# Moving the gate pieces ahead of the softmax and the value pieces behind it in a gated slot attention kernel

## The chip, the cores and the metric

The kernel runs on the 8 cores of one Trainium2 chip. The four batches are shared by pairs of cores: both cores of a pair do the attention of their batch, and each stores one half of the tokens at the end. The metric is the device time of the slowest core in microseconds; the median of three runs of the kernel before is 319.03 us (318.88 to 319.12).

## The reference

One decoder layer with a layer norm behind each of three parts: a gated slot attention over 256 tokens with 16 heads, a mixture that picks an expert by the token's id, and a mixture of feed-forward experts that picks two by a router. Only the attention matters here:

```
q, k, v, w = silu(conv4(h @ Wq)), silu(conv4(h @ Wk)), silu(conv4(h @ Wv)), silu(conv4(h @ Ww))
w = w / norm(w)
g = log_sigmoid(h @ Wf1 @ Wf2);  beta = sigmoid(h @ Wb);  gate = h @ Wg1 @ Wg2 + bg2
for each token t:                       # per head, 128 slots
    Sk = Sk * exp(g_t) + k_t (beta_t w_t)'
    a  = softmax(q_t Sk / sqrt(128))
    Sv = Sv * exp(g_t) + (beta_t w_t) v_t'
    o_t = a Sv
out = (o / rms(o) * norm_w * sigmoid(gate)) @ Wo
```

`conv4` is a causal convolution over four tokens, one weight per channel and tap. `exp(g_t)` is simply the sigmoid of the decay projection.

## The kernel before

**Groups.** The 16 heads are done in four groups of four (`body(h, ...)`, h = 0 to 3). The recurrence over 256 tokens is replaced by eight levels of doubling: level l joins a left block of 2^(l-1) tokens to the right block beside it. The decays of a level are kept as products over the right block (`p_of`) and the left block (`q_of`), made from level to level by GpSimd (`update`, lines 1426 to 1458) and ScalarE (`keep`, line 975). The logits of a level go through TensorE (`a_level`, `t_level`, `s_level`, lines 624 to 669), VectorE (`mask`, `scale`, lines 1173 to 1197) and GpSimd's additions into `s_t` (line 1468).

**One group on TensorE** (lines 611 to 782) runs in this order: the eight levels of the logits; transposes of the values (`values`, line 567); transposes of the logits (line 692); transposes of the probabilities behind the exponentials (line 701); the diagonal products (line 710); the W loop over the levels in the order 2, 3, 4, 5, 1, 6, 7, 8, counted k = 1 to 8 (lines 715 to 751), which turns probabilities into weights between tokens; the sums for the next group's diagonal (`diagonal`); the outputs (lines 760 to 768); the product with Wo of the group before; and the transposes of the normed outputs (line 781).

**Pieces.** The projections of the next group are cut into twelve pieces of two heads each and put by hand between these steps. Pieces 0 and 1 are w, 2 and 3 the keys, 4 and 5 the queries, 6 and 7 the values, 8 and 9 the decay gate, 10 and 11 the output gate. A piece goes to one of two PSUM banks, `J[i % 2]`, and so waits until its forerunner in that bank has been read (`pe_piece`, lines 488 to 513). A piece of the first eight is read by ScalarE (`act_tap`, line 866: the tap of the newest token) and then by VectorE (`dve_taps`, line 1101: three taps for each of two heads, six instructions). Behind its two pieces ScalarE does a silu in place (`act_silu`, line 874); the gate pieces are read by sigmoids (`act_sigmoid`, line 879).

**Where they stand.** TensorE does pieces 1 to 5 in levels 1 to 5, piece 6 behind level 8, piece 7 behind the transposes of the logits, piece 8 behind the diagonal products, piece 9 behind k=1, pieces 10 and 11 behind k=4 together with the sums of the squares of w (`w_norms`). ScalarE reads piece 7 behind the probabilities, then does the four silus, the square of w, the four sigmoids and the logarithms (`act_gates`, `act_logs`, lines 898 to 913), with three loads of its function table on the way: silu, sigmoid, logarithm and exponential. VectorE does the taps of piece 5 partly in level 6 and partly behind the last addition, those of piece 6 around its copy of the probabilities, and those of piece 7 behind that; then come the row sums, the copies of the diagonal (line 1251) and of each level k (line 1263) into `wd_t`.

**What waits for what in the W loop.** The matmuls of level k go to bank `TP[k % 2]` and wait for VectorE's copy of level k-2:

```
                pe.wait_ge(aps, 8 * h + k)
                if k <= 2:
                    pe.wait_ge(mxs, 2 * h + 2)
                else:
                    pe.wait_ge(wps, 8 * h + k - 1)
```

`aps` counts GpSimd's products of probabilities and decays (line 1488), `wps` VectorE's copies, the diagonal's among them. The eighth level is copied by ScalarE (line 1055). The values come into the group's outputs only, through `vc_t`.

**Queues.** All loads are issued by SyncE; a weight kind of the group after next is loaded when its two pieces are done (`load_kind`, line 421). The first group's own pieces are made ahead of the loop in another order (`FIRST`), which the change leaves as it is; its silu of the values stands in its level 5 (line 1035).

Of the kernel before, what the change touches and what calls it, by code (L numbers as in the profile page):

```python
# [45 lines left out]
TAPS = 4  # L46
# [29 lines left out]
PIECES = 12  # L76
HC = N // 2
# [33 lines left out]
def build(nc, a):  # L111
# [307 lines left out]
    def _(sp):  # L419
# [41 lines left out]
        def body(h, par, n, last, ahead):  # L461
            if not last:
                sp.wait_ge(wbs, h + 1)
                load_beta(h + 1)
            if ahead:
                for which in range(6):
                    sp.wait_ge(proj, PIECES * (h + 1) + 2 * which + 2)
                    load_kind(h + 2, which)

            if h == G - 2:  # L470
                sp.wait_ge(proj, PIECES * G)
                sp.wait_ge(sgd, 4 * G)
                sp.dma_start(wts[:, 0:X_COLS], a["w_mix"]).then_inc(d_tail[2], 16)
                sp.dma_start(tok, a["tokens"].to_broadcast([P, T])).then_inc(d_tail[0], 16)
            if not last and h > 0:
                sp.wait_ge(wo_d, h)
                load_wo(h + 1)
# [10 lines left out]
    def pe_piece(pe, h, i, bank=None):  # L488
        which, half = i // 2, i % 2
        pe.wait_ge(d_w[which], 16 * (h + 1))  # L490
        if bank is not None:
            pe.wait_ge(e_f1s, 2)
        elif i < 2:
            if h > 0:
                pe.wait_ge(sgd, 4 * h)
            if h == 1:
                pe.wait_ge(cvt, 3 * HP * (CONV_PIECES - 1 + i))
        elif i < CONV_PIECES + 2:
            pe.wait_ge(cvt, 3 * HP * (CONV_PIECES * h + i - 1))
        else:  # L500
            pe.wait_ge(sgd, 4 * h + i - CONV_PIECES - 1)
# [15 lines left out]
    def _(pe):  # L517
# [49 lines left out]
        def values(h, par):  # L567
            pe.wait_ge(sil, 4 * h + 4)
            pe.wait_ge(ams, 7 * h + 7)
            for i in range(NBLK):  # L570
                mm = nc.tensor.transpose(MP[i // 4][:, i % 4 * P:(i % 4 + 1) * P],
                                         pt(par, T_V)[:, i * P:(i + 1) * P], ident)
            mm.then_inc(vts, 1)
# [37 lines left out]
        def body(h, par, n, last, ahead):  # L611
# [7 lines left out]
            def wo_pieces():  # L619
                pe.wait_ge(sgd, 4 * (h + 1) if last else 4 * (h + 2))  # L620
                wo_product(h - 1, TP[1] if last else J[1])
# [50 lines left out]
            for l in range(1, LEVELS + 1):  # L672
# [9 lines left out]
                if l < LEVELS - 2:  # L682
                    piece(l)

            piece(LEVELS - 2)

            values(h, par)
# [7 lines left out]
            piece(LEVELS - 1)  # L695

            pe.wait_ge(vcs, 2 * h + 2)
# [15 lines left out]
            piece(2 * T_G)  # L713

            for k, l in enumerate(W_ORDER, 1):
# [29 lines left out]
                if k == 1:  # L745
                    piece(2 * T_G + 1)
                if k == 4:
                    piece(2 * T_S)
                    piece(2 * T_S + 1)
                    if not last:  # L750
                        w_norms(h + 1)
# [4 lines left out]

            pe.wait_ge(wps, 8 * h + 8)
# [140 lines left out]
    def act_gates(act, h, par):  # L898
        act_silu(act, h, par, T_W)
        act_square(act, h, par)  # L900
        act_silu(act, h, par, T_K)
        act_silu(act, h, par, T_Q)
        act_silu(act, h, par, T_V)
        for i in range(CONV_PIECES, PIECES):
            act_sigmoid(act, h, par, i)


    def act_logs(act, h):
        act.wait_ge(ssq, h + 1)
        if h > 0:  # L910
            nc.scalar.preload_act_table_set("natural_log_exp_and_others")
        for half in range(2):
            nc.scalar.activation(w2_t[:, half * HC:(half + 1) * HC], MP[half][:, :], ACT.Ln, bias=eps6).then_inc(lnr, 1)

# [12 lines left out]
    def _(act):  # L927
# [43 lines left out]
        def body(h, par, n, last, ahead):  # L971
# [49 lines left out]
            for l in range(1, LEVELS + 1):  # L1021
# [12 lines left out]
                if is_first(h) and l == LEVELS - 3:  # L1034
                    act_silu(act, 0, 0, T_V)
                if is_first(h) and l == LEVELS - 2:
                    nc.scalar.preload_act_table_set("natural_log_exp_and_others")

            if not last:
                act_tap(act, h + 1, nxt, LEVELS - 2)  # L1040
            act_values(act, h)

            for i in range(NBLK):
                if i % 4 == 0:
                    act.wait_ge(nmxs, 2 * h + i // 4 + 1)
                nc.scalar.activation(a_n[:, i * P:(i + 1) * P], TP[i // 4][:, i % 4 * P:(i % 4 + 1) * P], ACT.Exp,
                                     bias=nmx[:, i:i + 1], scale=SCALE).then_inc(exs, 1)
            act.wait_ge(at_d, 2 * h + 2)
            nc.scalar.activation(a_t[:, HC:], MP[1][:, :], ACT.Copy).then_inc(ats[1], 1)  # L1049
            if not last:  # L1050
                act_tap(act, h + 1, nxt, LEVELS - 1)
                act_gates(act, h + 1, nxt)
                act_logs(act, h + 1)
# [64 lines left out]
    def _(dve):  # L1118
# [50 lines left out]
        def body(h, par, n, last, ahead):  # L1169
# [29 lines left out]
            for l in range(1, LEVELS + 1):  # L1199
# [3 lines left out]
                if l < LEVELS - 2 and not last:  # L1203
                    dve_taps(dve, h + 1, nxt, l - 1)
                elif l == LEVELS - 2 and not last:
                    dve_taps(dve, h + 1, nxt, l - 1, (1,))
# [8 lines left out]
            if not last:  # L1215
                dve_taps(dve, h + 1, nxt, CONV_PIECES - 3, range(2, TAPS))

# [8 lines left out]
            if not last:  # L1226
                dve_taps(dve, h + 1, nxt, CONV_PIECES - 2, (1,))
            dve.wait_ge(at_d, 2 * h + 1)
            nc.vector.tensor_copy(a_t[:, 0:HC], MP[0][:, :]).then_inc(ats[0], 1)
            if not last:  # L1230
                dve_taps(dve, h + 1, nxt, CONV_PIECES - 2, range(2, TAPS))
                dve_taps(dve, h + 1, nxt, CONV_PIECES - 1)
# [26 lines left out]
            for k, l in enumerate(W_ORDER[:-1], 1):  # L1259
# [7 lines left out]
                if k == 4 and not last:  # L1267
                    qk1_product(h + 1, nxt)
            if not last:
# [315 lines left out]
```

## Time and profile before

| | |
|---|---|
| median of three runs | 319.03 us (318.88 to 319.12) |
| profiled execution, its own time | 318.02 us |
| span of the profiled core, the slowest | 315.9 us |
| spans of all cores | 313.2 to 315.9 us |
| TensorE matmuls, weight loads | 290.8 us (92%), 253.4 us (80%) |
| VectorE, ScalarE, GpSimd | 221.9 us (70%), 192.7 us (61%), 159.6 us (51%) |
| mean granted clock of TensorE on that core | 0.976 |

The profile is of one execution on the slowest core. A row of a timeline merges instructions of one line that follow each other; its time runs from the start of the first to the end of the last, and neighbours overlap, so that the cost of a group of instructions is read from its start to the start of the next. A wait is printed as idle time with what ended it. The granted clock is 1.00 for 2.4 GHz.

### The profile page before, as it was taken

The page shows a single profiled execution, that of the slowest core. Times are in us where ns is not written, and L with a number is a line of the kernel's source. Part 1 is how long each engine was busy: PE and PEld are TensorE (multiplying, and loading weights), DVE is VectorE, ACT ScalarE, POOL GpSimd, SP SyncE. Part 2 cuts the span into 40 slices and gives each one's busy share as a digit, 9 for nine tenths or more (in the row PEclk, how much of TensorE's full clock was granted, in tenths as well). Part 3 has the DMA queues.
Part 4 walks back from the last instruction along what each step waited for, and adds up shares of the span by engine and source line. Part 5 has one row for each costly group of instructions (what it writes and reads, how often), then busy time and mean ns, then how long its engine had stood idle before and what let it go on. Part 6 is the DMA issues. An engine that isn't in the chain of part 4 may idle for free. (4 is left out here: it accounts for less than half of the span.)

```text
span 315.9 us, 5456 instructions; the slowest of 8 cores (313.2 to 315.9 us)
## 1 busy us (share of the span) xinstructions
PE 290.8 (92%) x1984; PEld 253.4 (80%) x1984; DVE 221.9 (70%) x440; ACT 192.7 (61%) x360; POOL 159.6 (51%) x140
## 2 busy tenths in 40 slices
PE   6999899999988999999899999989989897999694
PEld 5676788988957899897789998968978697788592
DVE  1586698989838898895669989956745654546462
ACT  1388989859666994595588846954894401213060
POOL 0215299555556984174788831747899372000000
PEclk9899999999999999999999999999999899999879
DMA  7957731202111221021030000017420000000000
GB/s 174 322 106 259 238 131 64 62 11 67 35 53 50 66 70 66 11 91 33 2 133 3 0 3 0 0 39 275 115 86 2 0 2 2 0 0 0 2 1 17
DMA packets 6250, 20.46 MB, mean 65 GB/s; under 512 B 832, under 2 KB 1232, under 8 KB 5968
## 3 DMA queue, kind: packets, MB, share of 16 engines
q1 hardware_dynamic: 6224, 20.12, 20.5%
q8 instruction: 16, 0.26, 0.3%
q14 instruction: 10, 0.08, 0.1%
HBM read 19.97 MB, written 0.15 MB: 64 GB/s over the span
## 5 line engine op out<-in xcount | busy, mean ns | idle before, releaser
L1112 DVE SCALAR_TENSOR_TENSOR pre<-j,taps_t,pre 128x255 f32<-128x255 f32 (+2 forms) x192 | 77.9, 473 | 15.1 <-ACT pre L871 15.1
L508 PE MATMUL j<-x_t,wts 128*128 128x256 f32 x256 | 62.2, 387 | 4.6 <-DVE pre L1112 2.5
L508 PEld LDWEIGHTS j<-x_t,wts 128*128 128x128 f32 x256 | 47.3, 192 | 14.1 <-issue 8.5
L1488 POOL TENSOR_TENSOR ap_t<-a_t,lev 128x512 f32<-128x512 f32 x28 | 36.2, 1307 | 40.6 <-ACT a_t L1049 24.9
L1468 POOL TENSOR_TENSOR s_t<-s_t,tm_t 128x512 f32<-128x512 f32 x28 | 35.9, 1283 | 19.4 <-DVE tm_t L1196 19.1
L871 ACT ACTIVATE pre<-j,taps_t 128x256 f32<-128x256 f32 x64 | 26.7, 470 | 21.8 <-PE j L508 21.8
L1263 DVE COPY_PREDICATED wd_t<-msk,t 128x512 f32<-128x512 uint8 (+1 forms) x28 | 24.9, 890 | 17.0 <-PE t L548 7.9
L738 PEld LDWEIGHTS t<-ap_t,lev 128*128 128x128 f32 x256 | 30.4, 195 | 1.9 <-issue 1.6
L738 PE MATMUL t<-ap_t,lev 128*128 128x64 f32 x256 | 30.3, 276 | 1.2 <-DVE wd_t L1263 1.2
L667 PE MATMUL s<-am_t,rt_t 128*128 128x128 f32 x224 | 29.9, 278 | 1.4 <-issue 0.6
L667 PEld LDWEIGHTS s<-am_t,rt_t 128*128 128x128 f32 x224 | 27.2, 192 | 2.6 <-issue 1.0
L1196 DVE TENSOR_TENSOR tm_t<-s,lev 128x512 f32<-128x512 f32 x28 | 19.3, 691 | 12.9 <-PE s L667 12.9
L1501 POOL TENSOR_TENSOR sm<-sm 128x2 f32<-128x2 f32 (+1 forms) x3 | 2.0, 654 | 48.8 <-DVE sm L1314 48.8
L631 PEld LDWEIGHTS m<-pre,ap_t 128*128 128x128 f32 x192 | 24.6, 191 | 1.3 <-issue 0.5
L631 PE MATMUL m<-pre,ap_t 128*128 128x128 f32 x192 | 25.4, 275 | 0.0
L1445 POOL TENSOR_TENSOR lev<-lev 128x512 f32<-128x512 f32 x20 | 24.7, 1234 | 0.0
L1437 POOL TENSOR_TENSOR lev<-lev 128x512 f32<-128x512 f32 x20 | 22.7, 1137 | 3.5 <-ACT lev L982 3.5
L1007 ACT ACTIVATE rt_t<-t 128x512 f32<-128x512 f32 x28 | 16.4, 585 | 9.7 <-PE t L647 9.7
L1015 ACT ACTIVATE a_t<-lev 128x512 f32<-128x512 f32 x24 | 15.4, 641 | 4.2 <-POOL lev L1445 2.7
L1179 DVE TENSOR_TENSOR am_t<-m,cst 128x512 f32<-128x512 f32 x24 | 16.4, 682 | 1.0 <-PE m L631 1.0
L934 ACT ACTIVATE ap_t<-pre 128x512 f32<-128x512 f32 x24 | 15.1, 630 | 2.3 <-PE m L631 2.3
L876 ACT ACTIVATE pre<-pre 128x1024 f32<-128x1024 f32 x16 | 16.2, 1048 | 0.1
(187 smaller groups left out, 557.4 us busy)
## 6 DMA issues: line engine op xcount, KB each, us to landing
wts<-in_w_proj SPq DMA_DIRECT2D x16, 512.0 KB, 4.4
wts<-in_w_mix SPq DMA_DIRECT2D x1, 2259.0 KB, 10.1
wts<-in_w_low SPq DMA_DIRECT2D x8, 256.0 KB, 2.8
beta_b<-beta_scratch SPq DMA_DIRECT2D x4, 512.0 KB, 5.5
wo_t<-in_w_o SPq DMA_DIRECT2D x4, 512.0 KB, 5.5
pre<-in_w_ctx SPq DMA_DIRECT2D x1, 1024.0 KB, 7.0
cst<-in_consts SPq DMA_DIRECT2D x1, 576.0 KB, 10.7
og_t<-in_masks SPq DMA_DIRECT2D x1, 288.0 KB, 9.6
```

Source lines behind the costliest of these rows:

```text
L508: mm = nc.tensor.matmul(out, wts[:, o:o + P], x_t[:, c * T:(c + 1) * T], start=(c == 0), stop=(c == DC - 1))
L631: mm = nc.tensor.matmul(out[:, b * P:(b + 1) * P], left_stationary(keys, kl_t, b, l), right_of_batch(queries, b, l), start=True, stop=True)
L667: mm = nc.tensor.matmul(out[:, b * P:(b + 1) * P], buf(rt_t, l)[:, b * P:(b + 1) * P], buf(am_t, l)[:, b * P:(b + 1) * P], start=True, sto ...
L738: mm = nc.tensor.matmul(out[:, i * w2:(i + 1) * w2], q_of(par, l)[:, i * P:(i + 1) * P], ap[:, i * w2:(i + 1) * w2], start=True, stop=True)
L871: nc.scalar.activation(pt(par, which)[:, s * T:(s + 1) * T], J[i % 2][:, j * T:(j + 1) * T], ACT.Copy, scale=tap_col(h, s, which, TAPS - 1 ...
L1112: nc.vector.scalar_tensor_tensor(y[:, n:T], J[i % 2][:, j * T:(j + 1) * T - n], tap_col(h, s, which, TAPS - 1 - n), y[:, n:T], ALU.mult, A ...
L1196: nc.vector.tensor_tensor(compact(buf(tm_t, l), l), compact(SP_[l % 2][:, :], l), decay, ALU.mult).then_inc(sms, 1)
L1263: nc.vector.copy_predicated(right(wd_t[rows, :], l), compact(msk[rows, (l - 1) * HALF:l * HALF], l), compact(TP[k % 2][rows, :], l)).then_ ...
L1437: nc.gpsimd.tensor_tensor(halves(p_of(par, l), u)[:, :, 1, :], hp[:, :, 1, :], hp[:, :, 0, u - 1:u].to_broadcast([P, N // (2 * u), u]), AL ...
L1445: nc.gpsimd.tensor_tensor(halves(q_of(par, l), u)[:, :, 0, :], halves(qv, u)[:, :, 0, :], hp[:, :, 1, u - 1:u].to_broadcast([P, N // (2 * ...
L1468: nc.gpsimd.tensor_tensor(dst, dst, src, ALU.add).then_inc(sas, 1)
L1488: nc.gpsimd.tensor_tensor(compact(ap_t[:, k % APS * HALF:(k % APS + 1) * HALF], l), right(a_t[:, :], l), factor, ALU.mult).then_inc(aps, 1)
```

## The change

The pieces get an order of their own, 0 to 5, then 8 to 11, then 6 and 7. TensorE does the gate pieces 8 and 9 in levels 6 and 7, 10 and 11 behind level 8, the value piece 6 behind the transposes of the logits, 7 behind the diagonal products, and nothing more in the W loop but the value transposes behind k=2. ScalarE does the four sigmoids between the levels and the exponentials, with two table loads around them. The silu of a group's values is done in that group, behind the softmax, instead of in the group before. VectorE does all six taps of pieces 5 and 6 in one place each, and those of piece 7 behind the copy of k=5. SyncE loads the kinds in the new order.

```
+ORDER = (0, 1, 2, 3, 4, 5, 8, 9, 10, 11, 6, 7)
+def kind_done(which):
+    return max(ORDER.index(2 * which), ORDER.index(2 * which + 1)) + 1
...
-                for which in range(6):
-                    sp.wait_ge(proj, PIECES * (h + 1) + 2 * which + 2)
+                for which in sorted(range(6), key=kind_done):
+                    sp.wait_ge(proj, PIECES * (h + 1) + kind_done(which))
                     load_kind(h + 2, which)
...
         elif i < 2:
             if h > 0:
-                pe.wait_ge(sgd, 4 * h)
-            if h == 1:
-                pe.wait_ge(cvt, 3 * HP * (CONV_PIECES - 1 + i))
+                pe.wait_ge(cvt, 3 * HP * (CONV_PIECES * h - 1 + i))
+        elif i < 6 or h == 0:
+            pe.wait_ge(cvt, 3 * HP * (CONV_PIECES * h + i - 1))
+        elif i < CONV_PIECES:
+            pe.wait_ge(sgd, 4 * h + i - 3)
         elif i < CONV_PIECES + 2:
-            pe.wait_ge(cvt, 3 * HP * (CONV_PIECES * h + i - 1))
+            pe.wait_ge(cvt, 3 * HP * (CONV_PIECES * h + i - 3))
...
         def values(h, par):
             pe.wait_ge(sil, 4 * h + 4)
-            pe.wait_ge(ams, 7 * h + 7)
...
             def wo_pieces():
-                pe.wait_ge(sgd, 4 * (h + 1) if last else 4 * (h + 2))
+                if not last:
+                    pe.wait_ge(cvt, 3 * HP * CONV_PIECES * (h + 2))
...
-                if l < LEVELS - 2:
-                    piece(l)
-
-            piece(LEVELS - 2)
-
-            values(h, par)
+                if l < LEVELS:
+                    piece(ORDER[l])
+
+            piece(ORDER[LEVELS])
+            piece(ORDER[LEVELS + 1])
+
             pe.wait_ge(rts, 7 * h + 7)
...
-            piece(LEVELS - 1)
-
-            pe.wait_ge(vcs, 2 * h + 2)
+            piece(2 * T_V)
+
+            pe.wait_ge(ams, 7 * h + 7)
...
             mm.then_inc(w_d, 1)
-            piece(2 * T_G)
+            piece(2 * T_V + 1)
...
-                if k == 1:
-                    piece(2 * T_G + 1)
-                if k == 4:
-                    piece(2 * T_S)
-                    piece(2 * T_S + 1)
-                    if not last:
-                        w_norms(h + 1)
+                if k == 2:
+                    values(h, par)
+                if k == 4 and not last:
+                    pe.wait_ge(vcs, 2 * h + 2)
+                    w_norms(h + 1)
...
+            pe.wait_ge(vcs, 2 * h + 2)
             pe.wait_ge(wps, 8 * h + 8)
...
     def act_logs(act, h):
         act.wait_ge(ssq, h + 1)
-        if h > 0:
-            nc.scalar.preload_act_table_set("natural_log_exp_and_others")
...
-                if is_first(h) and l == LEVELS - 3:
-                    act_silu(act, 0, 0, T_V)
-                if is_first(h) and l == LEVELS - 2:
-                    nc.scalar.preload_act_table_set("natural_log_exp_and_others")

             if not last:
-                act_tap(act, h + 1, nxt, LEVELS - 2)
-            act_values(act, h)
+                nc.scalar.preload_act_table_set("sigmoid_and_others")
+                for i in range(CONV_PIECES, PIECES):
+                    act_sigmoid(act, h + 1, nxt, i, ORDER.index(i))
+                nc.scalar.preload_act_table_set("natural_log_exp_and_others")
...
+            if not last:
+                act_tap(act, h + 1, nxt, 2 * T_V, ORDER.index(2 * T_V))
             act.wait_ge(at_d, 2 * h + 2)
             nc.scalar.activation(a_t[:, HC:], MP[1][:, :], ACT.Copy).then_inc(ats[1], 1)
+            nc.scalar.preload_act_table_set("silu_and_others")
+            act_silu(act, h, par, T_V)
             if not last:
-                act_tap(act, h + 1, nxt, LEVELS - 1)
-                act_gates(act, h + 1, nxt)
+                act_silu(act, h + 1, nxt, T_W)
+                act_square(act, h + 1, nxt)
+                act_silu(act, h + 1, nxt, T_K)
+            act_values(act, h)
+            if not last:
+                act_silu(act, h + 1, nxt, T_Q)
+                act_tap(act, h + 1, nxt, 2 * T_V + 1, ORDER.index(2 * T_V + 1))
+            nc.scalar.preload_act_table_set("natural_log_exp_and_others")
+            if not last:
                 act_logs(act, h + 1)
...
-                if l < LEVELS - 2 and not last:
+                if l < LEVELS - 1 and not last:
                     dve_taps(dve, h + 1, nxt, l - 1)
-                elif l == LEVELS - 2 and not last:
-                    dve_taps(dve, h + 1, nxt, l - 1, (1,))
...
-            if not last:
-                dve_taps(dve, h + 1, nxt, CONV_PIECES - 3, range(2, TAPS))
...
-            if not last:
-                dve_taps(dve, h + 1, nxt, CONV_PIECES - 2, (1,))
             dve.wait_ge(at_d, 2 * h + 1)
             nc.vector.tensor_copy(a_t[:, 0:HC], MP[0][:, :]).then_inc(ats[0], 1)
             if not last:
-                dve_taps(dve, h + 1, nxt, CONV_PIECES - 2, range(2, TAPS))
-                dve_taps(dve, h + 1, nxt, CONV_PIECES - 1)
+                dve_taps(dve, h + 1, nxt, 2 * T_V)
...
                 if k == 4 and not last:
                     qk1_product(h + 1, nxt)
+                if k == 5 and not last:
+                    dve_taps(dve, h + 1, nxt, 2 * T_V + 1)
```

## Rows read from the trace of the kernel before

**Rows 1.** The page: busy time, share of the span and instructions.

```profile
PE 290.8 (92%) x1984; PEld 253.4 (80%) x1984; DVE 221.9 (70%) x440; ACT 192.7 (61%) x360; POOL 159.6 (51%) x140
```

**Rows 2.** Waits of TensorE, first group, 62.7 to 94.9: total, times, longest.

```profile
PE s L667 <- DVE am_t L1183: 0.5, 1, 0.5
PE t L738 <- DVE wd_t L1263: 0.4, 1, 0.4
PE j L508 <- DVE pre L1112: 0.3, 1, 0.3
```

**Rows 3.** Timeline of TensorE, second group: start, time, instruction, idle before.

```profile
125.06 2.15 PE L667 MATMUL s<-am_t,rt_t 128*128 128x128 f32 x16
127.05 1.89 PE L508 MATMUL j<-x_t,wts 128*128 128x256 f32 x8
128.78 1.04 PE L571 MATMUL m<-cst,pre 128*128 128x128 f32 x8
129.65 1.04 PE L692 MATMUL t<-cst,s_t 128*128 128x128 f32 x8
...
133.97 2.02 PE L710 MATMUL s<-a_t,bw_t 128*128 128x128 f32 x16
135.83 1.03 PE L512 MATMUL j<-f_t,wts 128*128 128x256 f32 x4
136.69 1.90 PE L738 MATMUL t<-ap_t,lev 128*128 128x64 f32 x16
138.43 1.08 PE L512 MATMUL j<-f_t,wts 128*128 128x256 f32 x4
...
147.03 1.88 PE L548 MATMUL m<-rt_t,ones_f 128*128 128x512 f32 x4
148.74 1.02 PE L548 MATMUL t<-ap_t,ones_f 128*128 128x512 f32 x2
...
151.32 1.12 PE L733 MATMUL t<-ap_t,lev 128*64 128x64 f32 x16 [0.93 <-DVE wd_t L1263]
152.37 1.16 PE L742 MATMUL t<-ap_t,lev 128*128 128x128 f32 x8
```

**Rows 4.** Timeline of ScalarE, second group.

```profile
131.38 2.18 ACT L1046 ACTIVATE am_t<-t,sm 128x128 f32<-128x128 f32 x8 [0.44 <-DVE sm L1224]
...
134.47 0.83 ACT L871 ACTIVATE pre<-j,taps_t 128x256 f32<-128x256 f32 x2
135.33 1.28 ACT L876 ACT_TABLE_LOAD   x1
136.62 1.06 ACT L876 ACTIVATE pre<-pre 128x1024 f32<-128x1024 f32 x1
...
142.92 1.09 ACT L885 ACTIVATE pre<-j 128x512 f32<-128x512 f32 x2
146.36 1.70 ACT L889 ACTIVATE pre<-j,taps_t 128x256 f32<-128x256 f32 x4 [2.36 <-PE j L512]
```

**Rows 5.** Timeline of VectorE, second group.

```profile
124.54 0.86 DVE L1112 SCALAR_TENSOR_TENSOR pre<-j,taps_t,pre 128x255 f32<-128x255 f32 x2
...
133.74 4.03 DVE L1112 SCALAR_TENSOR_TENSOR pre<-j,taps_t,pre 128x254 f32<-128x254 f32 x10
...
142.16 1.54 DVE L1134 TENSOR_TENSOR tm_t<-pre 128x1024 f32<-128x1024 f32 x1
...
149.87 2.08 DVE L1263 COPY_PREDICATED wd_t<-msk,t 128x512 f32<-128x512 uint8 x2 [2.56 <-PE t L548]
```

**Rows 6.** The page's DMA issues: count, KB each, median us to landing.

```profile
wts<-in_w_proj SPq DMA_DIRECT2D x16, 512.0 KB, 4.4
```

**Rows 7.** Window in the last group: length, busy time of each engine, PEclk, DMA.

```profile
249.20:252.30 3.10, 3.10 (x18) 3.10 (x18) 2.04 (x4) 0.60 (x1) 2.16 (x2) 0.59 0.00 0
```

**Rows 8.** Timeline of TensorE, last group.

```profile
249.20 3.25 PE L710 MATMUL s<-a_t,bw_t 128*128 128x128 f32 x16
252.24 7.71 PE L738 MATMUL t<-ap_t,lev 128*128 128x64 f32 x64
```

More of the change, by code:

```diff
@@ L895, in act_square @@
         nc.scalar.activation(w2_t[:, :], pt(par, T_W), ACT.Square).then_inc(w2s, 1)
[L898 to L905, printed above, removed]
     def act_logs(act, h):
         act.wait_ge(ssq, h + 1)
-        if h > 0:
-            nc.scalar.preload_act_table_set("natural_log_exp_and_others")
         for half in range(2):
```

## The prediction

> **What bounds the kernel now.** I read the page first: TensorE is busy 290.8 us of a span of 315.9 us [rows 1]. All its work for the four groups stays in the change, only its order alters, so the time can move only by what TensorE waits. The waits of TensorE in the stretch from the sixth level of the first group to its outputs came next: VectorE's copies before the level weights (0.4 us), and two waits of 0.5 and 0.3 us [rows 2] that only the first group has. Then I read the timelines of TensorE, ScalarE and VectorE over the same stretch of the second group, instruction by instruction [rows 3 to 5]. The reader is to see that TensorE's rows lie end to end from 125.06 on, with one printed wait of 0.93 us before the seventh level of the W loop, and that the four other engines are arranged around it. Last I read the final group, which has no pieces to fill with: its windows and its timeline [rows 7, 8].
>
> The profiled execution took 318.02 us (span 315.9); the median of the runs is 319.03, so 1.0 us is added at the end. A measurement of this kernel can tell about 0.2%, or 0.6 us, from no change.
>
> **The change, walked through one group.** I take the second group's clock and carry each engine's order as the diff leaves it.
>
> *Levels 6 to 8.* A gate piece costs 0.86 us (135.83 to 136.69) [rows 3]. The first one now stands behind level 6, so level 7's product, at 125.06 before, starts at 125.93. Levels 7 and 8 take 2.0 us together (125.06 to 127.05) and the second gate piece stands between them. It waits until VectorE has added all six taps of piece 5: there are six where two stood at 124.54 [rows 5], ten take 4.03 us, so six take 2.4 and end at 127.0, a wait of 0.1 us. Level 8 ends at 128.85, the two other gate pieces at 130.6. They would be held only if the sigmoid table's load (1.28 us) and a sigmoid (some 0.6; two take 1.09) began later than 126.9 [rows 4]; ScalarE has nothing left there but a copy. The transposes of the logits take 0.9 (128.78 to 129.65 is what eight transposes cost), to 131.5, and piece 6 takes 1.73 (127.05 to 128.78), to 133.3 [rows 3].
>
> *The exponentials.* Before, they began at 131.38, 1.73 us behind the start of the logits' transposes at 129.65 [rows 3, 4]; by that they would start at 132.3 now (130.6 plus 1.7). But ScalarE has to do the last gate piece's sigmoids first: that piece ends at 130.7, its two activations take 0.85 (four take 1.70), and the load of the exponential's table 1.28, so 132.9 [rows 4]. The sigmoids and that load are **the new cover lost**: they lay beside the W loop, and now they stand ahead of the softmax. The exponentials take 2.18 us, to 135.1, and the diagonal products start 0.4 behind their end (133.56 to 133.97 before), at 135.5. TensorE, free at 133.3, has 0.9 us of transposes in these 2.2 us: a wait of 1.3, where it lost 0.8 before (133.97 less 129.65, less 1.73 for piece 7 and twice 0.87). ScalarE's tap of piece 6 (0.83) now precedes its copy of the second half of the probabilities; I take 0.1 us for that at the second half, with 0 and 0.8 as ends. The diagonal products take 1.86, to 137.4 or 137.5; before they ended at 135.83 [rows 3].
>
> *W loop to its fifth level.* From there to the start of k=5 it was 12.9 us (135.83 to 148.74). Out go four gate pieces (0.86, 0.91 from 138.43 on, and about 1.8 for the last two) and the wait of 0.4 [rows 2, 3]; in come piece 7 (1.73) and the eight value transposes (0.87). With 1.74 for each of the levels k=1 to 4 (136.69 to 138.43) and 1.71 for the norms' sums (147.03 to 148.74) the sum is 11.3, so k=5 starts at 148.7, as before. The value transposes ask for the silu of the values, which ScalarE has after its copy, one load and one activation (136.4 plus 1.3 plus 1.1) at 138.7: no wait. ScalarE then does w and its square and the keys, stands for the value transposes until 143.7, and brings the silu of the queries at 145.8; VectorE's product for the diagonal (1.54 us [rows 5]) waits for that, and its copies of k=3 and k=4 stand behind it. They end at 148.1 and 148.8, in time for k=5 and k=6 by about half a microsecond. This is what would be **late next**.
>
> *The tail of the W loop.* Before, VectorE's copy of k=5 started at 149.87, 1.13 us behind the start of k=5, and the copy of k=6 followed at once; the two took 2.08 [rows 5]. Now the six taps of piece 7, 2.4 us, stand between them. k=7 needs only the copy of k=5 and starts as before, at about 151.3 [rows 3]. But k=8 shares its bank with k=6 and waits for k=6's copy: 149.8 plus 1.35 for k=5's copy, 2.4 for the taps, 0.7 for the copy and 0.14 until the matmul makes 154.3, against 152.37 [rows 3]. Queued behind it are the next group's diagonal, the outputs, and through ScalarE's copy of k=8 the norms' exponentials and the next bw, so the whole next group moves by **1.9 us**. The taps were free before because they stood where VectorE waited for others; VectorE was idle 2.56 us right before k=5's copy [rows 5], and the block is put on the other side of that copy.
>
> *The other groups.* The third group is the same: 1.9. The first had 0.5 and 0.3 us of waits more [rows 2], which came of the silu and the two table loads in its levels; these leave, so 1.9 less 0.8 is 1.1. The last group has no pieces and no taps; its value transposes move from before the softmax, where TensorE had to wait for the logits anyway, into levels k=1 to 4, which run end to end there (64 matmuls in 7.71 us [rows 8]): plus 0.9. Its two loads on ScalarE stand beside that work.
>
> *Queues.* SyncE issues the same loads; the value weights go last instead of fourth, a landing takes 4.4 us [rows 6], and their matmuls come most of a group later. GpSimd only gets its gates sooner; its products start with the second copy of the probabilities, ahead of piece 7 on TensorE. One table load per group is added to ScalarE, beside the W loop: nothing.
>
> **The sum**: 1.1 plus 1.9 plus 1.9 plus 0.9 is 5.8; 318.0 plus 5.8 is 323.8 by the profiled execution, and **324.8 us** against the median. Own range 322.9 to 326.7: a start walked over so many rows may be off by 0.6 us in each of three groups, which takes in the ends of the small terms.
>
> **The rivals.** *TensorE stays the bound throughout.* If the copy of k=6 ended before k=7's matmuls do (152.3), the tail would cost nothing, the wait of 0.4 would go in three groups and the 0.8 of the first; with 0.9 for the last group that is minus 1.1, **317.9 us**. It decides at that copy: everything up to it must run 2 us sooner. Against it: even without any of the 1.5 us of waits that I count up to k=5 the copy would be 0.4 late. For it: a busy TensorE hides waits that the rows don't print, and these might go. 0.08.
>
> *The clock falls.* In the last group TensorE had little but transposes from the end of its levels to 249; then the granted clock was 0.59 over 249.20 to 252.30, so mostly 1.2 GHz of 2.4 [rows 7]. The diagonal products took 3.04 us there (249.20 to 252.24) instead of 1.86, and the 64 matmuls after them 7.7 instead of about 7.1 [rows 3, 8]: 1.8 us. In the tail of the W loop TensorE would now idle 2.9 us of 4.6, in three groups; a fall in each adds 5.4, **330.2 us**. Against it: here the engine has been busy end to end up to that wait, which in the last group it had not. 0.12. The Trainium skill ("TensorE: Matmul & The Clock Gate", Part 1) says that "the default state is throttled, and activity releases the throttle"; the 0.59 of that stretch agrees.
>
> *Each load stands still behind itself.* If ScalarE paused behind a table load for as long as the load, the exponentials would come 2.6 us later in three groups, **332.5 us**. The rows speak against it: a tap ended at 135.30, the load ran from 135.33 for 1.28 us, and the silu began at 136.62 [rows 4]. 0.02. The Trainium skill ("ScalarE: Activation LUTs", What ACT_TABLE_LOAD costs) gives about 1380 ns of drain on top of 1283 ns for every switch. By that the sum would be some 8.3 us higher; the trace has the 1283 and not the drain.
>
> *All of it cancels*, with the wait at k=8 near a fifth of what I have and the tap's cost nothing: about 319.0. 0.03.
>
> **How the numbers follow.** The forecast has 0.75; the clock 0.12 and the drain 0.02 also end slower. Faster is 0.08, the same 0.03, slower 0.89. The range of 321.5 to 328.4 takes the forecast's own and one or two falls of the clock (326.6 and 328.4); left out are the first rival, the cancelling case, the drain and a clock that falls in all groups.
>
> **What the profile after would show.** Right: a TensorE wait of about 2 us before the matmuls of k=8, ended by VectorE's copy, in three groups; six taps between the copies of k=5 and k=6; a table load ending right before the exponentials, and TensorE's transposes of the probabilities stretched over more than 2 us; no wait of 0.4 before k=3. Wrong: no wait at k=8, exponentials that start straight behind the row maxima, or a last group that is no longer. A granted clock under 1.00 between the groups would be the second rival.

## The result and the profile after

The changed kernel takes a median of **330.18 us** against 319.07 for the kernel before in the same comparison: the ratio is **1.0322**, 95% interval 1.0276 to 1.0369. One of the four runs of each kernel was disturbed and is left out of the ratio; for the changed kernel 328.05, 330.04 and 330.32 us remain. Forecast were 324.8 us and a range of 321.5 to 328.4, so the sign was right, and the time lies above the range.

The profiled execution took 328.05 us. The page of its slowest core, core 5, answers to [rows 1] in its first line (busy time, share, instructions); the second is TensorE's granted clock in 40 slices of 8.16 us.

```profile
PE 297.9 (91%) x1984; PEld 257.1 (79%) x1984; DVE 221.6 (68%) x440; ACT 196.3 (60%) x363; POOL 160.9 (49%) x140
PEclk9999999999959999999599999997999799999969
```

The matmuls are the same 1984, and yet they are busy 7.1 us longer. The clock line says why: slices 12 and 20 (89.7 to 97.9 and 155 to 163 us) stand at 5, and these are the first two tails of the W loop. Slice 28, at 7, is the third, and slice 32 the last group's softmax; slice 39, behind the groups, stood low before too.

The view of the cores of the same execution gives span and mean granted clock. Three of the eight:

```profile
core 1: 318.9 us, clock 0.982
core 5: 326.3 us, clock 0.957
core 6: 319.0 us, clock 0.983
```

Cores with the same program differ by 7.4 us; before, the eight lay between 313.2 and 315.9. So there are two things to explain: what all cores lost, and what core 5 lost on top.

**What all cores lost.** The waits of TensorE on core 5 over the whole execution (total, times, longest), which answer to [rows 2]:

```profile
PE t L751 <- DVE wd_t L1260: 5.1, 3, 1.7
PE t L742 <- DVE wd_t L1260: 3.6, 4, 0.9
```

L751 is the eighth level, and its wait of 1.7 us in three groups is new. VectorE's timeline on core 5, second group, shows what it waits for ([rows 5] are those of before):

```profile
151.75 1.31 DVE L1260 COPY_PREDICATED wd_t<-msk,t 128x512 f32<-128x512 uint8 x1
152.86 2.40 DVE L1117 SCALAR_TENSOR_TENSOR pre<-j,taps_t,pre 128x255 f32<-128x255 f32 x6
155.17 1.46 DVE L1260 COPY_PREDICATED wd_t<-msk,t 128x512 f32<-128x512 uint8 x2
```

The six taps stand between the copies of k=5 and k=6, which before followed each other within 2.08 us [rows 5]. I measure a group by its **pitch**, from the start of k=8 to the next group's k=8. On core 1 the first two pitches are 62.06 and 63.93 us, against 60.20 and 62.05 before: plus 1.86 and plus 1.88, where 1.9 each was forecast. The last group's is 49.12 to 49.15 on six cores, and none of these kept its clock in that softmax (on core 4 the mean granted clock is 0.57 over 250.5 to 254.5). Before, it was 48.16 to 48.21 on cores whose clock held there and 49.04 to 49.12 on cores 0, 1 and 2, where it fell. So on cores that fell in both kernels the last group costs next to nothing more.

**What core 5 lost on top.** TensorE's timeline on core 5, second group (start, time, instruction, idle before), answers to [rows 3]:

```profile
135.26 2.06 PE L710 MATMUL m<-cst,am_t 128*128 128x128 f32 x8
137.15 2.21 PE L719 MATMUL s<-a_t,bw_t 128*128 128x128 f32 x16
...
153.21 1.12 PE L742 MATMUL t<-ap_t,lev 128*64 128x64 f32 x16 [0.94 <-DVE wd_t L1260]
156.03 2.04 PE L751 MATMUL t<-ap_t,lev 128*128 128x128 f32 x8 [1.70 <-DVE wd_t L1260]
157.86 3.62 PE L557 MATMUL s<-tm_t,ones_f 128*128 128x512 f32 x4
161.28 0.96 PE L770 MATMUL m<-vc_t,wd_t 128*128 128x128 f32 x4
```

The same matmuls on core 1:

```profile
153.26 1.13 PE L751 MATMUL t<-ap_t,lev 128*128 128x128 f32 x8 [1.71 <-DVE wd_t L1260]
154.23 1.88 PE L557 MATMUL s<-tm_t,ones_f 128*128 128x512 f32 x4
```

Both cores wait 1.7 us. Behind the wait core 1 does the eighth level in 1.13 and the next group's diagonal in 1.88 us; core 5 takes 2.04 and 3.62. The windows from 153 to 162 (length, busy time of each engine with its instructions, PEclk, DMA) show the granted clock, core 1 first, core 5 second:

```profile
153.00:162.00 9.00, 8.74 (x52) 7.42 (x53) 5.94 (x10) 4.87 (x10) 4.42 (x4) 1.00 0.01 2
153.00:162.00 9.00, 7.09 (x32) 4.95 (x33) 5.30 (x11) 2.19 (x4) 4.19 (x3) 0.62 0.01 2
```

1.00 is 2.4 GHz; a mean of 0.62 is a stretch mostly at the lower level, 1.2 GHz. On core 5 the clock begins to fall in the second gap itself: its mean is 0.74 over 154.4 to 156.0, where TensorE does nothing, and 0.50 over 156 to 162. Core 5 fell in all three tails, and its first two pitches are 64.96 and 66.86, each 2.9 us above core 1's; I call such a fall a whole one. Its third fall is one in part, of 1.6 us. Cores 0, 2 and 3 fell once, in part, in the first group's tail, for 1.35 to 1.55 us; cores 1, 4, 6 and 7 in none. In the two other runs left, of which only spans and clocks are on record, the slowest core was another each time (2 and 6, both with a mean clock of 0.958).

**The account** of 315.9 us on the slowest core before (core 1) and 326.3 on core 5 after: first k=8 at 91.07 instead of 92.17, minus 1.10; two pitches, plus 4.76 and 4.81 (of these 2.9 each is the clock); the last, 50.72 against 49.04, plus 1.68; behind it plus 0.25. The sum is 10.4, which is the difference of the spans. The early first k=8 is no gain of the change: it differs by 2.9 us between the cores of this execution, and these 2.9 are there already at the first sums for the norms, at 21.7 to 24.6 us, ahead of anything that the change moves.

### The profile page after: what moved, and what is told of

Same layout as the page of the kernel before. It is cut to its first block and busy times, and to the rows that moved or that the text cites. A ratio compares the mean times of both kernels' runs of the same rounds, so it can differ in the third digit from the quotient of the medians.

```text
span 326.3 us, 5461 instructions; the slowest of 8 cores (318.9 to 326.3 us)
## 1 busy us (share of the span) xinstructions
PE 297.9 (91%) x1984; PEld 257.1 (79%) x1984; DVE 221.6 (68%) x440; ACT 196.3 (60%) x363; POOL 160.9 (49%) x140
## 5 line engine op out<-in xcount | busy, mean ns | idle before, releaser
L517 PE MATMUL j<-x_t,wts 128*128 128x256 f32 x256 | 61.0, 382 | 3.1 <-DVE pre L1117 2.2
L1487 POOL TENSOR_TENSOR ap_t<-a_t,lev 128x512 f32<-128x512 f32 x28 | 37.5, 1354 | 38.0 <-ACT a_t L1045 25.9
L517 PEld LDWEIGHTS j<-x_t,wts 128*128 128x128 f32 x256 | 46.6, 190 | 11.9 <-issue 6.8
L747 PEld LDWEIGHTS t<-ap_t,lev 128*128 128x128 f32 x256 | 29.5, 192 | 0.2
L747 PE MATMUL t<-ap_t,lev 128*128 128x64 f32 x256 | 29.5, 273 | 0.0
L640 PEld LDWEIGHTS m<-pre,ap_t 128*128 128x128 f32 x192 | 24.6, 191 | 1.3 <-issue 0.5
```

The costliest lines, as they stand in the source:

```text
L517: mm = nc.tensor.matmul(out, wts[:, o:o + P], x_t[:, c * T:(c + 1) * T], start=(c == 0), stop=(c == DC - 1))
L640: mm = nc.tensor.matmul(out[:, b * P:(b + 1) * P], left_stationary(keys, kl_t, b, l), right_of_batch(queries, b, l), start=True, stop=True)
L747: mm = nc.tensor.matmul(out[:, i * w2:(i + 1) * w2], q_of(par, l)[:, i * P:(i + 1) * P], ap[:, i * w2:(i + 1) * w2], start=True, stop=True)
L1487: nc.gpsimd.tensor_tensor(compact(ap_t[:, k % APS * HALF:(k % APS + 1) * HALF], l), right(a_t[:, :], l), factor, ALU.mult).then_inc(aps, 1)
```

## The experiments

The theory after these readings: the six taps behind the copy of k=5 make the wait at k=8, and the two gaps in the tail (0.94 and 1.7 us) let the clock fall on some cores. The rivals: the clock falls for something else in the new order, such as the longer softmax; or part of the loss is not in the tail at all. Each expectation states its own theories. Unless it is said otherwise, an edit is made on the changed kernel.

**Fill the gaps.** Filling matmuls, whose products nobody reads, are put ahead of the two waits of the tail.

```
             for k, l in enumerate(W_ORDER, 1):
+                if k >= 7 and not last:
+                    keep_warm(3 if k == 7 else 7, out=J[0])
                 pe.wait_ge(aps, 8 * h + k)
```

> The changed kernel with extra matmuls of the identity into an idle bank ahead of the waits for k=7 (3) and k=8 (7) in the first three groups, so that TensorE stays at work while it waits; VectorE's order is untouched. The output stays the reference's. Theory A (the waits of 0.9 and 1.7 us in the tail of the W loop let the granted clock fall on some cores, and each fall costs 2.8 us there): the wait for the copy stays, no fall on any core, every core near a span of 319, time 324 to 325. Rival B (the falls come from the stretch around the exponentials, or from nothing in the tail): falls at half clock stay in some cores, time 328 to 331.

Measured: 323.85 us (322.94 to 325.36), ratio 1.0181 [1.0121, 1.0240]. TensorE of core 1, second group; L530 are the filling matmuls:

```profile
151.51 1.83 PE L530 MATMUL j<-cst 128*128 128x128 f32 x14
153.29 1.13 PE L753 MATMUL t<-ap_t,lev 128*128 128x128 f32 x8
154.26 1.88 PE L557 MATMUL s<-tm_t,ones_f 128*128 128x512 f32 x4
```

k=8 starts where it did without filling (153.26), so the wait is still there, filled. The diagonal takes 1.88 in all three tails of all eight cores, and the pitches are 62.1 and 63.95 everywhere. The ratio, times 319.03, is 324.8 us with an interval of 322.9 to 326.7: the forecast without the clock lies inside it, but that it lies in the middle is luck. So the gaps let the clock fall, and the falls are some 4.5 us of the time by the two ratios, some 6 by the two medians.

**Move the taps.** ScalarE's tap of piece 7 goes ahead of its copies of the values, VectorE's six taps from behind k=5 to behind k=2, ahead of a product that waits for ScalarE.

```
                 if k == 2 and not last:
+                    dve_taps(dve, h + 1, nxt, 2 * T_V + 1)
                     qk_product(h + 1, nxt)
...
-                if k == 5 and not last:
-                    dve_taps(dve, h + 1, nxt, 2 * T_V + 1)
```

> The changed kernel with the six taps of piece 7 put where VectorE idles 2.2 us, behind its copy of k=2, and ScalarE's tap of that piece put ahead of its copy of the values. Theory A: no wait at k=8 and no fall; two times 1.9 and 1.1 go, and only the 0.9 of the last group is left beside the 0.8 that the first gains, so 318.5 to 320 and all cores within 3 us. Rival B (the exponentials, which still start 0.6 us behind the row maxima and stretch TensorE's transposes, are what makes the clock fall): falls stay, 322 to 326. Rival C (VectorE is the bound of the W loop wherever the taps stand): the copies of k=3 and k=4 are late instead, TensorE waits before k=5, 322 to 324.

Measured: 318.19 us (317.62 to 319.29), ratio 0.9994 [0.9973, 1.0014]. TensorE of core 7, second group:

```profile
151.51 1.12 PE L742 MATMUL t<-ap_t,lev 128*64 128x64 f32 x16 [0.94 <-DVE wd_t L1260]
152.55 1.16 PE L751 MATMUL t<-ap_t,lev 128*128 128x128 f32 x8
```

And VectorE there:

```profile
143.64 2.40 DVE L1117 SCALAR_TENSOR_TENSOR pre<-j,taps_t,pre 128x255 f32<-128x255 f32 x6
145.96 1.99 DVE L1139 TENSOR_TENSOR tm_t<-pre 128x1024 f32<-128x1024 f32 x1
```

The wait at k=8 is gone, no tail falls on any core, and the pitches are 60.33 and 62.18, within 0.13 of before. The taps now stand where VectorE waited 2.16 us for the silu of the queries. So the place of these six instructions is nearly the whole loss of the middle groups, clock included; the rest of the new order costs 0.13 there.

**The block alone, on the kernel before.** Six operations of the taps' form are put between the copies of k=5 and k=6; their results are not used, and everything else stays. They wait for the sigmoids, which holds nothing up: they start 1.11 us behind the start of the copy of k=5, as on the changed kernel.

```
+                if k == 5 and not last:
+                    dve.wait_ge(sgd, 4 * (h + 2))
+                    for n in range(1, TAPS):
+                        for j in range(HP):
...
+                            nc.vector.scalar_tensor_tensor(spare[:, o + n:o + T], ..., ALU.mult, ALU.add)
```

> The kernel before, with nothing moved, and six extra instructions of the taps' form on VectorE (results go to an unused tile) between its copies of k=5 and k=6 in the first three groups. Theory A: a wait of 1.7 us before k=8 in three groups, so 5 to 6 us, plus 2.8 us for each fall of the clock on the slowest core: 324.5 without a fall, 327 to 333 with one to three. Rival B: the wait alone, 324 to 325, no fall, since softmax and exponentials are those of before. Rival D (the wait costs little, since what follows it has slack): 319 to 322.

Measured: 329.14 and 326.87 us, too few for an interval. TensorE of core 6, second group:

```profile
158.96 2.05 PE L743 MATMUL t<-ap_t,lev 128*128 128x128 f32 x8 [1.71 <-DVE wd_t L1264]
160.80 3.62 PE L549 MATMUL s<-tm_t,ones_f 128*128 128x512 f32 x4
```

The order before, with the block, has the same wait of 1.71 us and falls of the same size: spans of 318.9 to 327.1, pitches of 61.97 and 63.79 where the clock holds, 1.75 us more than before, and up to 64.85 and 66.83 where it falls. Cores 1, 2 and 3 fall in no tail. The changed softmax and its table loads are not needed for it.

**A smaller gap.** As in the move, but only two of the six taps go ahead; four stay behind k=5.

```
                 if k == 2 and not last:
+                    dve_taps(dve, h + 1, nxt, 2 * T_V + 1, (1,))
                     qk_product(h + 1, nxt)
...
-                    dve_taps(dve, h + 1, nxt, 2 * T_V + 1)
+                    dve_taps(dve, h + 1, nxt, 2 * T_V + 1, range(2, TAPS))
```

> As the changed kernel, but two of the six taps of piece 7 stand behind the copy of k=2 and four (1.6 us) stay behind the copy of k=5; ScalarE's tap of that piece stands ahead of the copy of the values. Theory A: the wait before k=8 is 0.9 us instead of 1.7, so 2.4 us less without any fall: 322 to 323, and with the shorter wait fewer falls or none. If falls come as often as with the whole block: 325 to 328.

Measured: 323.64 us (322.41 to 323.9), ratio 1.0155 [1.0109, 1.0201]. TensorE of core 6, second group:

```profile
154.00 2.04 PE L751 MATMUL t<-ap_t,lev 128*128 128x128 f32 x8 [0.93 <-DVE wd_t L1260]
155.83 2.68 PE L557 MATMUL s<-tm_t,ones_f 128*128 128x512 f32 x4
```

The wait is 0.93 and the pitches 61.30 and 63.15 where the clock holds. Four cores still fall: cores 1 and 2 in the first tail, core 3 in the third, and core 6, the slowest, in the second and the third. All five falls are in part, of 1.4 to 1.7 us each. The time lies between what was expected with falls as often and without any: with the smaller gap there was no whole fall in the profiled execution, but nearly as many falls, five where the changed kernel had six. The wait at k=7 alone (the move, and before [rows 3]) showed none.

**No loads around the gates.** On the moved kernel (that of the move) the sigmoids of three groups become Exp of -0.01 times their input, so that the two table loads around them go. Gates and decays are then not the reference's.

```
-                nc.scalar.preload_act_table_set("sigmoid_and_others")
                 for i in range(CONV_PIECES, PIECES):
-                    act_sigmoid(act, h + 1, nxt, i, ORDER.index(i))
-                nc.scalar.preload_act_table_set("natural_log_exp_and_others")
+                    act_sigmoid(act, h + 1, nxt, i, ORDER.index(i), func=ACT.Exp)
```

> The kernel with the taps of piece 7 in VectorE's idle place (e2_hole, 318.2 us), and in the first three groups the four sigmoids replaced by exponentials of a hundredth of the negative input, so that the two table loads between the levels and the softmax go; the gates and decays are then not the reference's. Theory A (the loads and sigmoids hold the exponentials by 0.9 us a group and everything up to k=5 is end to end): 0.8 to 0.9 less in three groups, 315.4 to 316. Rival E (VectorE's copies or the queries' silu are as late anyway, so an earlier softmax gains nothing): 317.6 to 318.6.

Measured: 316.95 us (316.58 to 318.86), ratio 0.9936 [0.9913, 0.9958]. The pitches are 59.54 and 61.40, 0.79 and 0.78 less, as expected. The first group gives 0.5, so the three give 2.1 and not 2.4; the time fell by 1.2 by the medians of the two comparisons and by 1.9 by their ratios to the kernel before, and lies above the expected range. The slowest core is set by more than the pitches. One term is the start: core 4, the slowest here, waits 2.8 us for its first weights and has its first k=8 at 93.21, core 2 waits 1.5 and has it at 88.89. Another is the clock in the last group and behind it.

**The last group in its old order.** On the moved kernel its value transposes go back ahead of the softmax, with the silu of its values in the group before.

```
             piece(ORDER[LEVELS + 1])
+            if last:
+                pe.wait_ge(ams, 7 * h + 7)
+                values(h, par)
...
-                if k == 2:
+                if k == 2 and not last:
                     values(h, par)
```

> The kernel with the taps in VectorE's idle place (e2_hole, 318.2 us), and the last group's value transposes put back ahead of its softmax, their silu into the W loop of the group before. Theory A (in the last group the transposes lie on the path behind k=2 and beside a wait ahead of the softmax): 0.9 less, 317.0 to 317.6. Rival: no change, because a clock that falls in the last group's thin stretch takes it.

Measured: 318.90 us (317.63 to 319.61), ratio 0.9993 [0.9975, 1.0012]. The last pitch is 48.18 where the clock holds (cores 2, 3 and 4), about 0.8 less than the 48.96 to 49.00 of the three cores that kept it there in the run with the tails filled; so the term forecast at 0.9 is there. Other cores fall in that softmax (49.1), as before [rows 7, 8], and the time does not move: the rival of the expectation came out. Part of the gain is taken back behind the last k=8, as the next run shows.

**And its softmax filled.** The same, with filling matmuls in the last group's two gaps.

```
                 values(h, par)
+                keep_warm(4, out=J[0])
...
                 pe.wait_ge(vcs, 2 * h + 2)
+                keep_warm(5, out=J[0])
```

> As the one before, with matmuls of the identity into an idle bank in the last group's thin stretch: four ahead of the transposes of the logits and five ahead of those of the probabilities. Theory A (the fall to half clock in the last group comes of the thin stretch and costs the slowest core 1.5 to 2 us): no core falls there, 315 to 316. Rival: the filling is too little or lies on the path, 317 to 318.5.

Measured: 317.48 us (317.03 to 319.11), ratio 0.9964 [0.9946, 0.9982]. The last pitch is 48.18 to 48.22 on all cores, the diagonal products take 2.02 instead of the 3.25 of [rows 8]. So the clock held, as theory A has it, but the time lies in the range of the rival. The slowest core, core 0, started late, with its first k=8 at 93.42. And the stretch behind the last k=8 grew. The windows from 32 to 44 us behind it, on the slowest core of the moved kernel and then of this one:

```profile
297.03:309.03 12.00, 9.29 (x57) 8.57 (x58) 7.43 (x31) 5.51 (x13) 0.70 (x1) 0.86 0.00 1
296.14:308.14 12.00, 9.30 (x50) 8.80 (x50) 6.90 (x29) 5.14 (x12) 0.70 (x1) 0.72 0.00 1
```

The granted clock is 0.72 there instead of 0.86, and from the last k=8 to the end it is 52.9 us instead of 51.4. The last pitch gained 2.1 on that core (50.28 to 48.18), and this takes 1.6 of it back. Why the clock stays low longer there is not shown.

**The same filling on the kernel before**, behind the values' transposes and ahead of the probabilities' in the last group.

```
             values(h, par)
+            if last:
+                keep_warm(4, out=J[0])
             pe.wait_ge(rts, 7 * h + 7)
...
             pe.wait_ge(vcs, 2 * h + 2)
+            if last:
+                keep_warm(5, out=J[0])
```

> The kernel before with nothing but the filling of the last group's thin stretch (four matmuls ahead of the transposes of the logits, five ahead of those of the probabilities). Theory A: no core falls to half clock there, the slowest core loses up to 1 us, 317.8 to 318.6; the pitch of the last group is 48.2 us on every core. Rival: the slowest core is set by its late start, no change, 318.8 to 319.4.

Measured: 317.80 us (317.32 to 319.00), ratio 0.9982 [0.9962, 1.0002]. The window that answers to [rows 7], on core 2:

```profile
249.20:252.30 3.10, 2.63 (x20) 2.27 (x20) 3.03 (x6) 0.86 (x3) 1.68 (x2) 1.00 0.00 0
```

The clock is 1.00 where it was 0.59, and the last pitch 48.16 to 48.21 on all cores. By the ratio the time is 0.6 us less, and the interval takes in no change.

**Sigmoids without their table.** On the moved kernel with the last group's old order and the filled softmax, the sigmoid is written, in three groups, as exp(-ln(1 + exp(-x))), whose functions are all in the table that the softmax uses. The first Exp reads the bank in the last levels; Ln and the second Exp run over 1024 columns at the end of ScalarE's W loop. It is the same function.

```
-                nc.scalar.preload_act_table_set("sigmoid_and_others")
                 for i in range(CONV_PIECES, PIECES):
-                    act_sigmoid(act, h + 1, nxt, i, ORDER.index(i))
-                nc.scalar.preload_act_table_set("natural_log_exp_and_others")
+                    act_gate_exp(act, h + 1, nxt, i, ORDER.index(i))
...
                 nc.scalar.preload_act_table_set("natural_log_exp_and_others")
+                act_gate_end(act, h + 1, nxt)
                 act_logs(act, h + 1)
```

> As e7_warm (317.5 us), with the sigmoids of the first three groups' pieces made without a load ahead of the softmax: an exponential of the negative input reads the bank in the last levels, and its logarithm of one plus it and a second exponential stand in ScalarE's idle place of the W loop, where the table of both is loaded anyway; the bias is negated once on VectorE. The output stays the reference's. Theory A (the loads hold the softmax by 0.8 us a group): 2.4 us less, 315.0 to 315.6, pitches of 59.5, 61.4 and 48.2 us. Rival F (the 4.2 us more on ScalarE push the logarithms of the norms past the diagonal sums, so the outputs wait): 317 to 319.

Measured: **315.89 us** (314.97 to 316.18), ratio **0.9894** [0.9876, 0.9912]: 1.1% under the kernel before, and just above the 315.0 to 315.6 that were expected. ScalarE of core 0, second group:

```profile
130.16 1.70 ACT L922 ACTIVATE pre<-j,negb 128x256 f32<-128x256 f32 x4 [1.16 <-PE j L524]
132.39 2.17 ACT L1072 ACTIVATE am_t<-t,sm 128x128 f32<-128x128 f32 x8 [0.53 <-DVE sm L1258]
...
146.50 2.19 ACT L928 ACTIVATE pre<-pre,ones_f 128x1024 f32<-128x1024 f32 x2
148.60 1.99 ACT L931 ACTIVATE pre<-pre 128x1024 f32<-128x1024 f32 x2
```

The exponentials again wait for VectorE's row maxima, as in [rows 4], and no longer for a load. The pitches are 59.54, 61.40 and 48.19; the 4.2 us of new activations cost none of them anything. The Trainium skill ("ScalarE: Activation LUTs", Table sets: the hidden batching unit) says that one set holds both exp and ln; the trace agrees, as the Ln of L928 (146.50) and the Exp of L931 (148.60) follow each other without a load.

## Why the prediction was wrong

**Right: the place and the size of the wait.** The walk had a wait of about 2 us before k=8 in three groups, ended by the copy behind the taps; it is 1.7, and k=8 moves by 1.86 and 1.88 where 1.9 was forecast. The move and the block alone show that these taps cause it: they are 1.75 of it, and the rest of the new order is the 0.13 that the move leaves, where the walk had nothing. The first group, from its sums for the norms to k=8, became 1.09 us longer, forecast 1.1. With the clock held by filling, the time agrees with the forecast within its interval.

**Wrong in part: the last group.** Plus 0.9 was forecast, and on cores that keep their clock it is 0.8. But the core that the forecast was added to had fallen there already: its 49.04 became 49.12 to 49.15, so that in the time the term was worth 0.1.

**Right: the cover lost in the softmax.** The load ends right before the exponentials, on core 5's ScalarE:

```profile
133.45 1.28 ACT L1035 ACT_TABLE_LOAD   x1
134.74 2.19 ACT L1040 ACTIVATE am_t<-t,sm 128x128 f32<-128x128 f32 x8
```

On core 1, whose first k=8 starts 0.97 us earlier than the clock of the walk, they start at 132.00; the walk had 132.9. TensorE's transposes of the probabilities are stretched over 2.06 us, and no wait of 0.4 before k=3 is left. The third rival falls with the same rows: the Exp starts 0.01 us behind the load. The Trainium skill ("ScalarE: Activation LUTs", What ACT_TABLE_LOAD costs) would have some 1.4 us of drain there; the measurement decides, and there is none to see. That the loads cost 0.79 a group together is what the run without them shows.

**Wrong: the second rival, "the clock falls".** The prediction priced it at 1.8 us a fall and gave it 0.12, with the ground that "here the engine has been busy end to end up to that wait, which in the last group it had not". Three things failed there.

- *The ground.* Being busy before the tail did not keep the clock. With 0.94 and 1.7 us idle and only the seventh level between, it fell in or behind the second gap on some cores; filling both gaps ended that on all. The trace before had spoken against the ground already: up to 244.2 us TensorE was busy in the last group's levels too, 7.58 of 8.20 us, and between that and the fall of [rows 7] stand waits of 0.84 and 1.04 and eight transposes that took 2.05 instead of 1.06, at the pace of the exponentials:

```profile
245.21 1.06 PE L692 MATMUL t<-cst,s_t 128*128 128x128 f32 x8 [0.84 <-DVE s_t L1213]
247.31 2.05 PE L701 MATMUL m<-cst,am_t 128*128 128x128 f32 x8 [1.04 <-ACT am_t L1046]
```

- *The price.* A whole fall cost 2.9 us, not 1.8. The last group's row, from which the price came, stretched the diagonal products by 1.2 us [rows 3, 8]; here k=8 grew by 0.9 and the next diagonal by 1.7, and more behind them. That the rival's own 330.2 us is the median is luck. It has three falls at 1.8, together 5.4; the profiled execution had two whole ones at 2.9 and one of 1.6 on its slowest core, together 7.4. Two other terms took back 3.0: core 5's first k=8 came at 91.07, where the walk's 92.17 and the first group's 1.1 give 93.3, and the last group cost 0.1 and not 0.9. The forecast for that execution, 323.8, with these makes 328.2; it took 328.05.
- *The slowest of eight.* The walk followed one core, and the range took in a fall or two of it. The time is that of the slowest core, and eight cores have three tails each. A fall that half of the cores escape altogether still sets the metric: each of the three runs had a core at a mean clock of 0.957 or 0.958, and it was the slowest.

The first rival and the cancelling case fell with the wait itself: the copy of k=6 stood where the walk put it. What decides on which core the clock falls stays open; the runs show only that the slowest core was another one in each.

## What to carry to other kernels

Put work on an engine where that engine itself waits for somebody, and not between two results that another engine needs in a row: the same six taps cost some 1.75 us a group behind one copy, before any fall of the clock, and at most 0.13 three copies earlier. Where a change makes TensorE wait in a tail with little to do, price the wait and the fall of the clock, and for a metric of the slowest core ask whether any core will fall, not whether one will; filling matmuls tell the two prices apart. A table load that was hidden beside other work costs its time as soon as it stands ahead of a softmax, and writing the function with those of the softmax's table removes it.

## What the runs showed that I had not expected

- TensorE's clock fell to 1.2 GHz behind two waits of 0.94 and 1.7 us, though the engine had been busy end to end until then: the diagonal's four matmuls took 3.62 instead of 1.88 us. It happened on four of the eight cores of one execution, on three of these once and on one three times.
- With the second wait at 0.93 us it still fell on four cores, on one of them twice; with the first alone, on none.
- Removing time from a group need not show: with the last group in its old order its pitch was 0.8 us less on cores that kept their clock, and the ratio moved by 0.1 of a per cent or less. A clock that fell there on some cores, a stretch behind the last k=8 that the clock made longer or shorter by 1.6 us, and a first k=8 anywhere between 89 and 95 us decide which core is the slowest.
